# The passage to the sorted stage: count, weight fetches, last eviction and six sorting DMAs moved

## The chip, the cores and the metric

One Trainium2 chip, one core. The metric is the device time of one execution in microseconds. The engines TensorE (PE), VectorE (DVE), ScalarE (ACT), GpSimd (POOL) and SyncE (SP) each run their own queue of instructions in program order and meet only at semaphores; a `wait_ge` holds back all that stands behind it on its engine.

## The reference

The input x holds 32 sequences of 256 tokens with 128 features, all fp32. One layer of two halves is computed, each with a residual and a layer norm:

```python
xp = x @ in_proj_w.T + in_proj_b;  x1, x2 = split(xp)           # 256 channels each
u = silu(causal depthwise conv of 4 taps over x1, + conv_b)
h = dA * h + dB * u_t;  y = sum_n(C * h)                        # state space, 16 states a channel
x = layernorm(x + (y * silu(x2)) @ out_proj_w.T + out_proj_b)
h = layernorm(x) * gamma + beta
shared = silu(h @ q(sw1).T) @ q(sw2).T                          # q: ternary weights
probs = softmax(h @ router_w.T);  e = argmax(probs)             # 8 experts, one for each token
routed = max(probs) * (silu(h @ q(ew1[e]).T) @ q(ew2[e]).T)
out = layernorm(x + shared + routed)
```

## The kernel before

The 8192 tokens are cut into 16 blocks of 512 and into 64 tiles of 128. Four stages follow each other. Convolution and state space come first, up to about 146 us. The gating stage then runs over the blocks k = 0 to 15: TensorE projects block k (`project`), VectorE takes the moments of its rows (`moments`, ending in `var_a`), GpSimd raises these to the power -1/2 (`root`, line 1282, called `kk(k)` here), VectorE computes the router's logits with the result (`shift_and_logits`, line 1088), and ScalarE evicts the normalised rows from PSUM (`normalise`, line 649). PSUM banks 2 and 3 hold the output tiles of an even block, 4 and 5 those of an odd one.

Beside this the tokens are routed, in three batches of blocks: 0 to 4, 5 to 9 and 10 to 15 (20, 20 and 24 tiles). Routing a batch takes 29 small stages on VectorE (`route(b, s)`, s = 0 to 28). Stages 0 to 5 find each token's expert; TensorE then counts the tokens of each expert (`count`, line 456); stages 6 to 22 give every token its place; stages 23 to 27 list the pages; TensorE spreads that list over the partitions (`spread_queue`, line 463); stage 28 stores it. GpSimd writes the rows of a batch, sorted by expert, to DRAM with one indirect DMA for each tile (`sort_rows`, line 1303), after `widths` (line 1287) has filled in a column. The sorted rows form pages of 128 tokens, each of one expert.

The sorted stage runs over 71 positions j, one page each. SyncE loads page j (line 323). Pages 0 to 12 need batch 0 sorted, pages 13 to 32 batch 1, pages 33 to 70 batch 2:

```python
if j == FIRST[b]:                                    # FIRST = (0, 13, 33); line 313
    sp.wait_ge(S[f"scat{b}"], 16 * TB * ROUTE[b])    # all sorting DMAs of batch b
```

TensorE transposes pages in groups of four (`turn(g)`, line 479); `turn(0)` stands ahead of `project(15)`, and `turn(j // 4 + 1)` behind `up(j)` for j = 0, 4, 8, ..., so that `turn(3)`, pages 12 to 15, stands at j = 8. ScalarE evicts them (`keep_h`). `up(j)` multiplies a page by the shared weights (line 506) and by its expert's (line 509); ScalarE applies silu (`hidden(j)`, line 703); `down(j)` multiplies again (lines 520, 523). VectorE adds the parts (`add_shared`, line 1142, `add_routed`, line 1148), takes moments (lines 1156, 1163), works out a root with some steps for every few pages, and copies the expert's weights for position j + 4 into one of four buffers (`fetch`, line 1113); `fetch(j)` waits for `down(j - 4)`, and every fourth one loads registers first. ScalarE finishes the rows (`finish`, line 711) and GpSimd scatters them to the output (`scatter`, line 1320), one indirect DMA a page.

VectorE does stages 0 to 5 of batch 2 between the last block and position 0, and the later ones between the operations of the first positions, at the four places m = 0 to 3 of each position, by `in_between(j, m)`. Of GpSimd's queue around the change: for each k comes `root(k)`, then sorting DMAs of batch 0 (k = 7 to 11, four each) or of batch 1 (k = 12, 13, 14, three each); behind the loop the last eleven of batch 1, `widths(2)`, the 24 of batch 2, and the scatters.

Of the kernel before, what the change touches and what calls it, by code (L numbers as in the profile page):

```python
# [24 lines left out]
NBLK = TOK // BLK  # L25
# [15 lines left out]
NPOS = NT + NE - 1  # L41
# [8 lines left out]
WS = 4  # L50
# [11 lines left out]
def build(nc, xT, in_wT, in_w_nat, in_b, conv_w, conv_b, a_log, b_par, c_par, log_dt, out_wT, out_w_nat, out_b,  # L62
# [4 lines left out]
    with ExitStack() as ctx:  # L67
# [262 lines left out]
        def _(pe):  # L330
# [182 lines left out]
            def down(j):  # L513
                pe.wait_ge(S["d_act"], j + 1)
                if D_PREV[j] >= 0:
                    pe.wait_ge(S["d_f"], D_PREV[j] + 1)
                if D_BANK[j] == 6:
                    pe.wait_ge(S["r_dve"], r_at(NB - 1, 28))
                for h in range(FH):
                    mm(bank[D_BANK[j]][:, 0:DM], hs[j % 4][:, h * P:(h + 1) * P], w2T[:, h * P:(h + 1) * P],  # L520
                       start=(h == 0), stop=(h == FH - 1))
                for h in range(FH):
                    last = mm(bank[D_BANK[j]][:, DM:2 * DM], hs[j % 4][:, FF + h * P:FF + (h + 1) * P],  # L523
                              ws[j % WS][:, 1, h * P:(h + 1) * P], start=(h == 0), stop=(h == FH - 1))
                last.then_inc(S["d_o"], 1)
# [3 lines left out]
            pe.wait_ge(S["c_lg"], NBLK - 1)  # L529
            for j in range(NPOS + 2):  # L530
                if j == 2:
                    pe.wait_ge(S["c_z"], NT)
                    pe.wait_ge(S["c_lg"], NBLK)
                if j < NPOS:
                    up(j)
                if j % LOAD == 0 and j // LOAD + 1 < NG:
                    turn(j // LOAD + 1)
                if j == 1:
                    count(NB - 1)
                if j >= 2:  # L540
                    down(j - 2)
                if j == 8:
                    spread_queue(NB - 1)

# [2 lines left out]
        def _(act):  # L547
# [95 lines left out]
            def normalise(k):  # L643
                act.wait_ge(S["c_lg"], k + 1)
                if k == 7:
                    act.wait_ge(S["w_sub"], 2 * WC)
                for j in range(TB):
                    t = TB * k + j
                    af(z_rows[:, t, 0:DM], out_tile(k, j), ACT.Copy, scale=kk[:, t:t + 1]).then_inc(S["c_z"], 1)  # L649
# [31 lines left out]
            for k in range(NBLK):  # L681
# [12 lines left out]
                        exponentials(b)  # L694
                if k < 3 or 4 <= k < 9:
                    scale_rows(k)
            normalise(NBLK - 1)

            def hidden(j):
                act.wait_ge(S["d_up"], j + 1)  # L700
                if j >= 4:
                    act.wait_ge(S["d_o"], j - 3)
                af(hs[j % 4], bank[2 + j % 3][:, :], ACT.Silu).then_inc(S["d_act"], 1)  # L703
# [10 lines left out]
            for j in range(F_AT[-1] + 1):  # L714
                if j < NPOS:
                    hidden(j)
                    if j % LOAD == 0 and j // LOAD + 1 < NG:
                        keep_h(j // LOAD + 1)
                if j == 1:
                    exponentials(NB - 1)  # L720
                for t in range(NPOS):
                    if F_AT[t] == j:
                        finish(t)
# [3 lines left out]
        def _(dve):  # L727
# [326 lines left out]
            def beside(k, m):  # L1054
                at = 2 * (NP - W_AT) + 3 * k + (2, 6, 10).index(m) if m in (2, 6, 10) else 6 * WC
                if at < 6 * WC:
                    prepare_weights(at)
                for b in range(NB - 1):
                    g = 14 * (k - R_BLK[b + 1]) + m
                    if 0 <= g <= 5:  # L1060
                        route(b, g)
                    elif 17 <= g <= 38:
                        route(b, g - 11)
                    elif g == 45:
                        route(b, 28)
# [17 lines left out]
            def shift_and_logits(k):  # L1083
                dve.wait_ge(S["c_k"], k + 1)
                cols = slice(TB * k, TB * (k + 1))
                at = 1024 + 1024 * (k % 2)
                raw = banks[:, at:at + 1024].rearrange("p (n x) -> p n x", n=2)[:, :, 0:2 * XW]
                v.tensor_tensor(logits[:, :, cols].rearrange("p e (n j) -> p n j e", n=2),  # L1088
                                raw.rearrange("p n (j w) -> p n j w", j=2)[:, :, :, DM:XW],
                                kk[:, cols].rearrange("p (n j a) -> p n j a", n=2, a=1).broadcast_to([P, 2, 2, NE]), ALU.mult)\  # L1090
                    .then_inc(S["c_lg"], 1)
                beside(k, 12)
                beside(k, 13)
# [9 lines left out]
            def fetch(j):  # L1103
                if j % LOAD == 0:
                    for b in range(NB):
                        if j <= FIRST[b] < j + LOAD:
                            dve.wait_ge(S["r_dve"], r_at(b, 28))
                    dve.load(at_regs, weights_at[0:1, j:j + LOAD])
                at = dve.snap(at_regs[j % LOAD], min_val=0, max_val=(NE - 1) * FF)
                if j >= WS:  # L1110
                    dve.wait_ge(S["d_o"], j - WS + 1)
                routed = u_reg[:, FF:FF + 2 * GW].rearrange("p (m x) -> p m x", m=2)
                v.tensor_copy(ws[j % WS], routed[:, :, bass.ds(at, FF)]).then_inc(S["d_w"], 1)  # L1113
# [6 lines left out]
            for k in range(NBLK):  # L1120
                if k + 1 < NBLK:
                    gate_mul(k + 1)
                beside(k, 0)
                if k == NBLK - 1:
                    dve.wait_ge(S["w_c"], 9)
                    for j in range(WS):
                        fetch(j)
                moments(k)
                if k + 3 < NBLK:
                    gather(k + 3, 0)  # L1130
                beside(k, 10)
                if k + 3 < NBLK:
                    gather(k + 3, 1)
                beside(k, 11)
                shift_and_logits(k)

            def add_shared(j):
                g, m = divmod(j, LOAD)
                dve.wait_ge(S["d_o"], j + 1)
                if j >= FR:  # L1140
                    dve.wait_ge(S["d_y"], j - FR + 1)
                v.scalar_tensor_tensor(out=fb[j % FR], in0=zs[j % ZN][:, 0:DM], scalar=zs[j % ZN][:, DM + 2:DM + 3],  # L1142
                                       in1=bank[D_BANK[j]][:, 0:DM], op0=ALU.mult, op1=ALU.add).then_inc(S["d_f1"], 1)

            def add_routed(j):
                g, m = divmod(j, LOAD)
                dve.wait_ge(S["d_f1"], j + 1)
                v.scalar_tensor_tensor(out=fb[j % FR], in0=bank[D_BANK[j]][:, DM:2 * DM],
                                       scalar=zs[j % ZN][:, DM + 1:DM + 2], in1=fb[j % FR], op0=ALU.mult,
# [41 lines left out]
                route(NB - 1, stage)  # L1191

            def in_between(j, m):
                stage = 6 + 4 * j + m
                if stage <= 27:
                    route(NB - 1, stage)
                elif j == 9 and m == 2:
                    route(NB - 1, 28)
                for n in range(NR - 1):
                    rate = 1 if n < NR - 2 else 2  # L1200
                    for step in range(rate * (4 * (j - ROOTS[n + 1]) + m - 3), rate * (4 * (j - ROOTS[n + 1]) + m - 2)):
                        if 0 <= step <= RT_STEPS:
                            row_root(n, step)
# [21 lines left out]
        def _(pool):  # L1225
# [70 lines left out]
            def sort_rows(b, first, last):  # L1296
                if first == 0:
                    pool.wait_ge(S["r_dve"], r_at(b, 22))
                    pool.wait_ge(S["r_sinv"], b + 1)
                    pool.wait_ge(S["c_z"], R_TILE[b + 1])  # L1300
                    pool.wait_ge(S["r_cst"], 13)
                for t in range(R_TILE[b] + first, R_TILE[b] + last):
                    g.indirect_dma_start(sorted_rows, bass.IndirectOffsetOnAxis(ap=slot[:, t:t + 1], axis=0),  # L1303
                                         z_rows[:, t, :], None).then_inc(S[f"scat{b}"], 16)

            for k in range(NBLK):
                root(k)
                if k == WC:
                    row_numbers()
                for b in range(NB - 1):  # L1310
                    if k == R_BLK[b + 1]:
                        widths(b)
                if 7 <= k < 12:
                    sort_rows(0, 4 * (k - 7), 4 * (k - 6))
                elif 12 <= k < NBLK - 1:
                    sort_rows(1, 3 * (k - 12), 3 * (k - 11))

            def scatter(j):
                pool.wait_ge(S["d_y"], j + 1)
                g.indirect_dma_start(out, bass.IndirectOffsetOnAxis(ap=zs[j % ZN][:, DM:DM + 1].bitcast(I32), axis=0),  # L1320
                                     yt[j % YR], None).then_inc(S[f"d_sc{j % YR}"], 16)

            sort_rows(1, 9, 20)
            widths(2)
            sort_rows(2, 0, 24)
            for j in range(NPOS):
# [9 lines left out]
    return 2 + b * sum(R_STEPS) + sum(R_STEPS[:s + 1]) + more  # L1336


D_BANK = [(5, 7)[j % 2] if j < 10 else 5 + j % 3 for j in range(NPOS)]
D_PREV = [max((i for i in range(j) if D_BANK[i] == D_BANK[j]), default=-1) for j in range(NPOS)]  # L1340
RT_STEPS = 12
TURN_AT = 5
# [43 lines left out]
```

## Time and profile before

| | us |
|---|---|
| median of 3 runs (lowest, highest) | 414.49 (414.34, 415.38) |
| the profiled execution | 413.38 |
| its span, first to last instruction | 411.5 |
| TensorE busy in the span | 343.2 (83%) |
| VectorE busy | 321.2 (78%) |
| ScalarE busy | 252.8 (61%) |
| GpSimd busy | 215.2 (52%) |

The granted clock of TensorE is 0.944 of 2.4 GHz in the mean. The busy times are sums over stages with different limits: the convolution is paced by VectorE, the state space by TensorE, the passage to the sorted stage by several engines in turn, the sorted stage by TensorE. The times of the rows below count from the start of the span. In them a matmul's duration is that of one pass through a pipeline: four in a row start 0.11 us apart, and the next group starts before the last one's modelled end.

### The profile page before, as it was taken

The page shows a single profiled execution, that of the slowest core. Times are in us where ns is not written, and L with a number is a line of the kernel's source. Part 1 is how long each engine was busy: PE and PEld are TensorE (multiplying, and loading weights), DVE is VectorE, ACT ScalarE, POOL GpSimd, SP SyncE. Part 2 cuts the span into 40 slices and gives each one's busy share as a digit, 9 for nine tenths or more (in the row PEclk, how much of TensorE's full clock was granted, in tenths as well). Part 3 has the DMA queues.
Part 4 walks back from the last instruction along what each step waited for, and adds up shares of the span by engine and source line. Part 5 has one row for each costly group of instructions (what it writes and reads, how often), then busy time and mean ns, then how long its engine had stood idle before and what let it go on. Part 6 is the DMA issues. An engine that isn't in the chain of part 4 may idle for free.

```text
span 411.5 us, 8345 instructions
## 1 busy us (share of the span) xinstructions
PE 343.2 (83%) x2621; PEld 255.9 (62%) x2621; DVE 321.2 (78%) x1076; ACT 252.8 (61%) x488; POOL 215.2 (52%) x227
## 2 busy tenths in 40 slices
PE   3849999549999989999875975899999999999900
PEld 1314433114444457787753865799999999999900
DVE  7999999947787789889766853977777777888850
ACT  5949999945545558788635626235656556567520
POOL 3226575642110002242888787777777754556771
PEclk9969999959999999999999796999999999999975
DMA  4116654229340012121221151233333322211110
GB/s 108 51 43 129 116 110 103 77 91 292 156 170 2 2 39 65 52 64 40 93 68 49 47 112 54 64 90 85 81 98 89 93 67 76 77 53 46 53 52 19
DMA packets 46972, 32.65 MB, mean 79 GB/s; under 512 B 26721, under 2 KB 39777, under 8 KB 46929
## 3 DMA queue, kind: packets, MB, share of 16 engines
q1 hardware_dynamic: 41168, 18.07, 19.0%
q0 software_dynamic: 5184, 13.78, 9.5%
q8 instruction: 21, 0.34, 0.4%
q10 hardware_dynamic: 576, 0.27, 0.3%
q14 instruction: 23, 0.18, 0.1%
HBM read 16.23 MB, written 13.77 MB: 73 GB/s over the span
## 4 chain that ended last, share of the span: by engine, by line
PE 54%; DVE 25%; POOL 12%; issue 5%; ACT 1%; DMA 1%; SPq 0%; POOLq 0%; DVEq 0%; ACTq 0%
DVE work L785 9%; PE bank L509 7%; PE bank L520 7%; PE bank L523 7%; PE bank L506 7%; POOL sorted_rows L1303 7%; PE bank L367 6%; PE bank L385 5%; DVE u_reg L807 4%; PE bank L428 4%; PE bank L396 4%; PE bank L448 3%; POOL kk L1282 2%; PE bank L446 2%; PE bank L479 2%
## 5 line engine op out<-in xcount | busy, mean ns | idle before, releaser
L1320 POOL DMA_INDIRECT out<-u_reg,e_reg x71 | 69.1, 973 | 36.3 <-ACT u_reg L711 24.1
L703 ACT ACTIVATE u_reg<-bank 128x512 f32<-128x512 f32 x71 | 42.4, 598 | 60.6 <-PE bank L509 59.4
L1303 POOL DMA_INDIRECT sorted_rows<-t_reg,slot x64 | 66.3, 1036 | 19.8 <-issue 17.8
L1246 POOL TENSOR_TENSOR work<-work 128x512 f32<-128x512 f32 x32 | 40.9, 1301 | 40.7 <-DVE work L785 29.2
L1282 POOL TENSOR_TENSOR kk<-var_a,half_neg 128x4 f32<-128x4 f32 x16 | 16.5, 1032 | 64.2 <-DVE var_a L1079 63.9
L509 PE MATMUL bank<-u_reg 128*128 128x128 f32 x284 | 44.8, 281 | 2.1 <-DVE u_reg L1113 2.1
L506 PE MATMUL bank<-u_reg 128*128 128x128 f32 x284 | 43.8, 277 | 1.7 <-ACT t_reg L649 1.7
L1142 DVE SCALAR_TENSOR_TENSOR u_reg<-e_reg,bank 128x128 f32<-128x128 f32 x71 | 24.6, 346 | 24.5 <-PE bank L523 23.0
L520 PE MATMUL bank<-u_reg 128*128 128x128 f32 x284 | 43.6, 276 | 0.0
L523 PE MATMUL bank<-u_reg 128*128 128x128 f32 x284 | 43.3, 275 | 0.0
L344 PE MATMUL bank<-work,w_in 128*128 128x512 f32 x64 | 34.2, 659 | 10.1 <-DVE work L785 9.5
L448 PE MATMUL bank<-w_ext,work 128*128 128x136 f32 x256 | 41.7, 287 | 0.0
L509 PEld LDWEIGHTS bank<-u_reg 128*128 128x128 f32 x284 | 37.8, 194 | 2.7 <-DVE u_reg L1113 2.6
L506 PEld LDWEIGHTS bank<-u_reg 128*128 128x128 f32 x284 | 38.0, 194 | 1.9 <-issue 1.8
L520 PEld LDWEIGHTS bank<-u_reg 128*128 128x128 f32 x284 | 37.7, 193 | 0.2 <-issue 0.2
L523 PEld LDWEIGHTS bank<-u_reg 128*128 128x128 f32 x284 | 37.4, 192 | 0.0
L1113 DVE COPY u_reg<-u_reg 128x512 f32 x71 | 31.1, 441 | 7.6 <-issue 6.3
L448 PEld LDWEIGHTS bank<-w_ext,work 128*128 128x128 f32 x256 | 36.1, 198 | 0.0
L711 ACT ACTIVATE u_reg<-u_reg,late 128x128 f32<-128x128 f32 x71 | 33.1, 485 | 4.7 <-DVE late L1187 4.7
L446 PE MATMUL bank<-x_ext,e_reg 128*128 128x136 f32 x128 | 27.1, 295 | 10.2 <-DVE work L908 5.1
L649 ACT ACTIVATE t_reg<-bank,kk 128x128 f32<-128x128 f32 x64 | 18.2, 370 | 26.0 <-DVE logits L1088 26.0
L616 ACT ACTIVATE u_reg<-bank 128x512 f32<-128x512 f32 x32 | 17.4, 595 | 24.5 <-PE bank L396 24.5
(198 smaller groups left out, 756.5 us busy)
## 6 DMA issues: line engine op xcount, KB each, us to landing
work<-xT SPq DMA_DIRECT2D x32, 256.0 KB, 2.8
sorted_rows<-o_reg POOLq DMA_DIRECT2D x6, 786.0 KB, 4.5
e_reg<-sorted_rows SPq DMA_DIRECT2D x71, 65.5 KB
out<-u_reg,e_reg POOLq DMA_INDIRECT x71, 2.2
t_reg<-t_reg SPq DMA_DIRECT2D x8, 128.0 KB, 3.4
work<-ew SPq DMA_DIRECT2D x8, 128.0 KB, 4.3
t_reg<-ew SPq DMA_DIRECT2D x1, 1024.0 KB, 9.2
sorted_rows<-t_reg,slot POOLq DMA_INDIRECT x64, 2.5
```

Of the source, the lines that this page charges most:

```text
L344: mm(bank[2 * (k % 2) + h][:, :], w_in[:, h * P:(h + 1) * P], xT_sb[k % 2], start=True, stop=True).then_inc(S["a_x1"], 1)
L446: mm(out_tile(k, j), xb[k % 3][:, cols], x_ext[:, :], start=True, stop=False)
L448: last = mm(out_tile(k, j), yT[k % 3][h][:, cols], w_ext[:, h, :], start=False, stop=(h == NH - 1))
L506: mm(bank[2 + j % 3][:, h * P:(h + 1) * P], w1T[:, h * P:(h + 1) * P], moving, start=True, stop=True)
L509: last = mm(bank[2 + j % 3][:, FF + h * P:FF + (h + 1) * P], ws[j % WS][:, 0, h * P:(h + 1) * P], moving, start=True, stop=True)
L520: mm(bank[D_BANK[j]][:, 0:DM], hs[j % 4][:, h * P:(h + 1) * P], w2T[:, h * P:(h + 1) * P], start=(h == 0), stop=(h == FH - 1))
L523: last = mm(bank[D_BANK[j]][:, DM:2 * DM], hs[j % 4][:, FF + h * P:FF + (h + 1) * P], ws[j % WS][:, 1, h * P:(h + 1) * P], start=(h == 0), ...
L703: af(hs[j % 4], bank[2 + j % 3][:, :], ACT.Silu).then_inc(S["d_act"], 1)
L785: v.scalar_tensor_tensor(out=av, in0=x1p[k % 2][h][:, :, tap:tap + SEQ], scalar=conv_w_sb[:, h, tap:tap + 1], in1=prev, op0=ALU.mult, op1= ...
L1246: g.tensor_tensor(acc[k % 3][h], acc[k % 3][h], tmp[h], ALU.add).then_inc(S["a_add"], 1)
L1303: g.indirect_dma_start(sorted_rows, bass.IndirectOffsetOnAxis(ap=slot[:, t:t + 1], axis=0), z_rows[:, t, :], None).then_inc(S[f"scat{b}"], 16)
L1320: g.indirect_dma_start(out, bass.IndirectOffsetOnAxis(ap=zs[j % ZN][:, DM:DM + 1].bitcast(I32), axis=0), yt[j % YR], None).then_inc(S[f"d_ ...
```

## The change

Five moves, all around the end of the gating stage; nothing is computed differently. TensorE runs `down(0)` ahead of its wait for the last block's eviction and logits, and the count of batch 2 behind `down(1)` (j = 3) instead of behind `up(1)`. For that the two banks of the first ten positions change places, so that `down(0)` writes bank 7. ScalarE evicts the last block behind `hidden(0)`, and takes batch 2's exponentials behind `hidden(3)` instead of `hidden(1)`. VectorE makes the first four weight fetches ahead of block 14's logits, instead of ahead of block 15's moments, and routing stages 6 to 27 of batch 2 lie one position later each: 6 to 9 in position 1, ..., 26 and 27 in position 6. GpSimd issues six sorting DMAs of batch 1 behind `root(15)`, instead of three behind `root(13)` and three behind `root(14)`, so that 17 stand in a row there.

```diff
--- before.py
+++ after.py
@@ -529,16 +529,17 @@
             pe.wait_ge(S["c_lg"], NBLK - 1)
             for j in range(NPOS + 2):
                 if j == 2:
+                    down(0)
                     pe.wait_ge(S["c_z"], NT)
                     pe.wait_ge(S["c_lg"], NBLK)
                 if j < NPOS:
                     up(j)
                 if j % LOAD == 0 and j // LOAD + 1 < NG:
                     turn(j // LOAD + 1)
-                if j == 1:
+                if j >= 3:
+                    down(j - 2)
+                if j == 3:
                     count(NB - 1)
-                if j >= 2:
-                    down(j - 2)
                 if j == 8:
                     spread_queue(NB - 1)
 
@@ -694,7 +695,6 @@
                         exponentials(b)
                 if k < 3 or 4 <= k < 9:
                     scale_rows(k)
-            normalise(NBLK - 1)
 
             def hidden(j):
                 act.wait_ge(S["d_up"], j + 1)
@@ -714,9 +714,11 @@
             for j in range(F_AT[-1] + 1):
                 if j < NPOS:
                     hidden(j)
+                    if j == 0:
+                        normalise(NBLK - 1)
                     if j % LOAD == 0 and j // LOAD + 1 < NG:
                         keep_h(j // LOAD + 1)
-                if j == 1:
+                if j == 3:
                     exponentials(NB - 1)
                 for t in range(NPOS):
                     if F_AT[t] == j:
@@ -1121,10 +1123,6 @@
                 if k + 1 < NBLK:
                     gate_mul(k + 1)
                 beside(k, 0)
-                if k == NBLK - 1:
-                    dve.wait_ge(S["w_c"], 9)
-                    for j in range(WS):
-                        fetch(j)
                 moments(k)
                 if k + 3 < NBLK:
                     gather(k + 3, 0)
@@ -1132,6 +1130,10 @@
                 if k + 3 < NBLK:
                     gather(k + 3, 1)
                 beside(k, 11)
+                if k == NBLK - 2:
+                    dve.wait_ge(S["w_c"], 9)
+                    for j in range(WS):
+                        fetch(j)
                 shift_and_logits(k)
 
             def add_shared(j):
@@ -1191,8 +1193,8 @@
                 route(NB - 1, stage)
 
             def in_between(j, m):
-                stage = 6 + 4 * j + m
-                if stage <= 27:
+                stage = 2 + 4 * j + m
+                if 6 <= stage <= 27:
                     route(NB - 1, stage)
                 elif j == 9 and m == 2:
                     route(NB - 1, 28)
@@ -1312,15 +1314,15 @@
                         widths(b)
                 if 7 <= k < 12:
                     sort_rows(0, 4 * (k - 7), 4 * (k - 6))
-                elif 12 <= k < NBLK - 1:
-                    sort_rows(1, 3 * (k - 12), 3 * (k - 11))
+                elif k == 12:
+                    sort_rows(1, 0, 3)
 
             def scatter(j):
                 pool.wait_ge(S["d_y"], j + 1)
                 g.indirect_dma_start(out, bass.IndirectOffsetOnAxis(ap=zs[j % ZN][:, DM:DM + 1].bitcast(I32), axis=0),
                                      yt[j % YR], None).then_inc(S[f"d_sc{j % YR}"], 16)
 
-            sort_rows(1, 9, 20)
+            sort_rows(1, 3, 20)
             widths(2)
             sort_rows(2, 0, 24)
             for j in range(NPOS):
@@ -1336,7 +1338,7 @@
     return 2 + b * sum(R_STEPS) + sum(R_STEPS[:s + 1]) + more
 
 
-D_BANK = [(5, 7)[j % 2] if j < 10 else 5 + j % 3 for j in range(NPOS)]
+D_BANK = [(7, 5)[j % 2] if j < 10 else 5 + j % 3 for j in range(NPOS)]
 D_PREV = [max((i for i in range(j) if D_BANK[i] == D_BANK[j]), default=-1) for j in range(NPOS)]
 RT_STEPS = 12
 TURN_AT = 5
```

## Rows read from the trace of the kernel before

**Rows 1.** Page of the profile, part 4: the chain that ended last, by engine.
```profile
PE 54%; DVE 25%; POOL 12%; issue 5%; ACT 1%; DMA 1%; SPq 0%; POOLq 0%; DVEq 0%; ACTq 0%
```

**Rows 2.** Busy time by stretch: us, engines' busy us (instructions), granted clock, DMA share, GB/s.
```profile
227.02:232.00 4.98, 4.98 (x22) 4.98 (x23) 4.98 (x34) 3.13 (x5) 3.68 (x4) 0.51 0.12 41
...
251.57:256.50 4.93, 4.93 (x23) 4.93 (x24) 0.00 (x0) 2.83 (x4) 3.73 (x4) 0.57 0.18 57
...
269.73:391.00 121.27, 121.26 (x1079) 120.90 (x1077) 95.57 (x455) 71.91 (x142) 81.11 (x84) 1.00 0.28 75
```

**Rows 3.** GpSimd in order of time: start, us, engine, line, operation, tiles, [idle before].
```profile
235.94 1.04 POOL L1282 TENSOR_TENSOR kk<-var_a,half_neg 128x4 f32<-128x4 f32 x1
...
244.35 1.09 POOL L1303 DMA_INDIRECT sorted_rows<-t_reg,slot  x1 [0.30 <-issue]
...
246.76 1.04 POOL L1282 TENSOR_TENSOR kk<-var_a,half_neg 128x4 f32<-128x4 f32 x1
...
248.00 1.03 POOL L1303 DMA_INDIRECT sorted_rows<-t_reg,slot  x1 [0.20 <-issue]
...
260.83 0.96 POOL L1303 DMA_INDIRECT sorted_rows<-t_reg,slot  x1 [0.30 <-issue]
...
297.10 0.96 POOL L1303 DMA_INDIRECT sorted_rows<-t_reg,slot  x1 [0.31 <-issue]
...
373.17 0.96 POOL L1320 DMA_INDIRECT out<-u_reg,e_reg  x1 [0.60 <-ACT u_reg L711]
```

**Rows 4.** SyncE's queue in order of time: issues of pages 3, 13 and 15.
```profile
237.46 0.33 SPq L323 DMA_DIRECT2D e_reg<-sorted_rows  x1
...
263.49 0.33 SPq L323 DMA_DIRECT2D e_reg<-sorted_rows  x1
...
264.62 0.33 SPq L323 DMA_DIRECT2D e_reg<-sorted_rows  x1
```

**Rows 5.** TensorE in order of time, same columns; weight loads left out.
```profile
227.02 0.79 PE L446 MATMUL bank<-x_ext,e_reg 128*128 128x136 f32 x2 [4.84 <-DVE work L908]
...
239.45 0.33 PE L479 MATMUL bank<-ident,e_reg 128*128 128x128 f32 x1 [0.17 <-DMA e_reg<-sorted_rows]
...
242.05 0.63 PE L448 MATMUL bank<-w_ext,work 128*128 128x136 f32 x4
...
251.57 1.01 PE L456 MATMUL bank<-o_reg,late 128*128 128x192 f32 x2 [4.77 <-DVE o_reg L955]
...
269.73 0.60 PE L479 MATMUL bank<-ident,e_reg 128*128 128x128 f32 x4
...
270.61 0.61 PE L523 MATMUL bank<-u_reg 128*128 128x128 f32 x4
...
271.06 0.60 PE L463 MATMUL bank<-o_reg,late 128*128 128x256 f32 x2
...
308.52 0.60 PE L479 MATMUL bank<-ident,e_reg 128*128 128x128 f32 x4
```

**Rows 6.** VectorE in order of time, same columns, 239 to 270 us.
```profile
239.52 0.23 DVE L1079 TENSOR_SCALAR var_a<-mv 128x4 f32<-128x4 f32 x1
...
243.69 1.58 DVE L1113 COPY u_reg<-u_reg 128x512 f32 x4 [0.62 <-issue]
...
245.19 0.88 DVE L1070 BATCH_NORM_STATS2 stats<-bank 128x6 f32<-128x128 f32 x4
...
251.16 0.36 DVE L955 TENSOR_TENSOR o_reg<-late,o_reg 128x192 f32<-128x192 f32 x1
...
256.68 0.35 DVE L1142 SCALAR_TENSOR_TENSOR u_reg<-e_reg,bank 128x128 f32<-128x128 f32 x1 [5.17 <-PE bank L523]
...
268.70 0.43 DVE L1113 COPY u_reg<-u_reg 128x512 f32 x1
...
269.04 0.34 DVE L1142 SCALAR_TENSOR_TENSOR u_reg<-e_reg,bank 128x128 f32<-128x128 f32 x1
...
269.96 0.28 DVE L1037 TENSOR_SCALAR o_reg<-ident,o_reg 128x128 f32<-128x128 f32 x1
```

## The prediction

> **What bounds the kernel now.** I read the chain that ended last first. By engine it is TensorE for 54%, VectorE 25% and GpSimd 12% [rows 1]; GpSimd's part is its sorting DMAs in the passage, just ahead of the last stage, in which it is TensorE. Then the busy time by stretch: from 269.73 to 391.00 us TensorE is busy for 121.26 of 121.27 us at the full granted clock [rows 2], and GpSimd's scatters, back to back from 373.17 us [rows 3], close the run. So whatever shifts TensorE at 269.73 us shifts the end by as much: nothing behind it has idle time to give back. That instant is `turn(3)`, the transposes of pages 12 to 15 [rows 5]. The question is when the changed kernel gets past `turn(3)`.
>
> Then I read each engine's instructions from 235 to 272 us, in order of time. TensorE stood still for 4.77 us before the count of the last batch, waiting for VectorE's first routing steps [rows 5]. This is the hole the change closes. The same view of GpSimd shows the second thing: from `kk(13)` at 235.94 us to the end of batch 1's sorting at 261.79 us it hardly rests, and each sorting DMA takes 1.28 us from start to start (248.00 to 260.83 is ten steps) [rows 3]. SyncE's DMA view shows why this matters: page 13 is the first that waits for all 20 sorting DMAs of batch 1; it is issued at 263.49 us, 1.70 us after the last of them left GpSimd, and page 15 at 264.62 us [rows 4]. Page 3 was issued at 237.46 us and transposed at 239.45 us, when TensorE was waiting for it, so a page needs 2.0 us [rows 4, 5]. Page 15 was thus there at 266.6 us, and its transpose, the last of the four that start at 269.73 us, came at 270.06 us: batch 1's pages have a slack of 3.4 us, no more.
>
> **The change part by part.**
> GpSimd first. `kk(13)` ends at 236.98 us as before [rows 3]. Three sorting DMAs no longer follow it, so `kk(14)` waits only for VectorE's `var_a` of block 14, which ends at 239.74 us [rows 6]: GpSimd rests 2.8 us and is done with `kk(14)` at 240.85 us. VectorE then makes the four fetches: 0.6 us for loading registers and 1.50 us for four copies (243.69 to 245.19 us) [rows 6], so 239.74 + 2.1 = 241.9 us. They now stand ahead of block 14's logits, which thus come 1.0 us later than their `kk` allows, yet 0.95 us earlier than before. The wait ahead of them, for the ninth kept weight block, is met: ScalarE has it ahead of `normalise(13)`, which `project(15)` needed for its start at 239.7 us. Block 15's moments no longer stand behind the fetches but behind `project(15)`, whose last matmuls run from 242.05 to 242.68 us [rows 5]; from their start to that of `kk(15)` it is 1.57 us (245.19 to 246.76) [rows 3, 6], so `kk(15)` starts at 244.3 us instead of 246.76: **2.47 us earlier**, after another 3.4 us of rest on GpSimd.
>
> Now the price of that. Behind `root(15)` stand 17 sorting DMAs of batch 1 instead of 11. The last of them ended at 261.79 us; it now ends at 261.79 - 2.47 + 6 x 1.28 = **267.0 us, 5.2 us later**. Everything queued behind it moves with it: SyncE's pages 13 to 15 (and all later ones in its queue), `widths(2)`, the sorting of batch 2 and the scatters. Page 15 is issued at 269.8 us and is there at 271.8 us; its transpose starts there instead of at 270.06 us. With 0.1 us for a transpose at half clock, `down(6)` comes **1.9 us later** than before. The bounds of this term: a pitch of 1.26 (0.96 and the gap of 0.30) for all 17 gives 1.6, six steps longer by 0.13 us (below) give 2.7.
>
> TensorE's side. `up(0)`, `turn(1)`, `up(1)` run about 0.9 us earlier, `down(0)` follows without a wait (its `hidden(0)` is done while `up(1)` runs; into the bank of index 7, free since the weights were turned), and the last `normalise`, though behind `hidden(0)` now, starts at about 245.8 us, when its `kk` is there. The count no longer holds anything: VectorE ends its first six routing steps 4.76 us after `kk(15)` starts (246.76 to 251.52) [rows 3, 6], so at 249.05 us, and TensorE reaches the count later than that. VectorE then starts position 0 at 249.1 instead of 256.68 us, and from there to the fetch for position 8 it took 12.45 us (256.68 to 269.13) [rows 6]; the shifted stages put no more work into that stretch. So `up(8)` is done by about 261.5 us, **some 8 us ahead** of before. But `turn(3)` stands next in TensorE's order, and its pages are there only at 271.8 us. The whole lead is waited away, and with it everything the other parts may cost ahead of this place: the exponentials and their two table loads behind `hidden(3)`, the copies, the swapped banks. They cost nothing as long as this wait of about 10 us covers them; without it, the next to come would be VectorE with its 12.45 us for five positions, 2.5 us each, against the 1.8 us of TensorE's 16 matmuls a position (four groups of 0.45, 270.61 to 271.06) [rows 5].
>
> Two costs follow the wait. First, routing stage 27 of the last batch moved from position 5 to position 6. `spread_queue` comes right after `down(6)` in TensorE's order and needs stage 27; VectorE's stages 26 and 27 now stand behind `add_shared(6)`, which needs `down(6)`. From `add_shared` to the end of stage 27 it is 1.20 us (269.04 to 270.24) [rows 6]; before, `spread_queue` started 0.16 us ahead of the modelled end of `down(6)` (270.61 + 0.61 against 271.06) [rows 5]. With about 0.1 us for two handovers that is **1.45 us** of TensorE, with nothing beside it; the bounds are 1.2 and 1.7.
>
> Second, the clock. After the 4.77 us of idle time ahead of 251.57 us the granted clock was 0.57 over the next 4.93 us, in which TensorE was always busy; after the 4.84 us ahead of 227.02 us it was 0.51 over 4.98 us [rows 2, 5]. That is the level of 1.2 GHz for most of it, and costs 0.43 x 4.93 = 2.1 us and 0.49 x 4.98 = 2.4 us of work. These two losses vanish or stay as they are: the first lies ahead of `turn(3)` and brings nothing, the second is not touched. But the new wait is twice as long and must bring a third one, right behind `turn(3)`: `down(6)`, `spread_queue`, `up(9)`. I take **2.1 us**, the nearer row; with `down(6)` alone at the lower level it is 0.9 (two groups of 0.45 us at half speed), with the longer of the two stretches and a little more it is 2.8.
>
> Batch 2 pays nothing further. Its last sorting DMA started at 297.10 us [rows 3]; by the same 0.96 + 1.70 + 1.13 + 2.0 us page 35 was there at 302.9 us and was turned after 308.52 us [rows 5], a slack of 5.6 us, against a shift of GpSimd of 5.2 us at most, while TensorE itself moves back. The scatters start later too, but GpSimd catches up at 1.26 us a page against TensorE's 1.94 (20 positions from 269.73 to 308.52 us) [rows 5] long before 373 us.
>
> The sum: 1.9 + 1.45 + 2.1 = **5.45 us**. The profiled execution took 413.38 us (span 411.5 us), so 418.8 us for it; it lies 1.1 us under the median of the runs, 414.49 us. The prediction is for the median: **419.9 us**.
>
> **A rule weighed against a row.** The sorting DMA at 244.35 us, which lay beside the four copies from 243.69 to 245.27 us, took 1.09 us against 0.96 for its like [rows 3, 6]: 0.13 us more. Six fetches (positions 4 to 9) lie beside the 17 sorting DMAs, so 0.8 us at most by that row, which the pitch of 1.28 mostly holds already. The Trainium skill, "SBUF — State Buffer", section "SBUF: two separate sides", says that such a copy of fp32 from SBUF to SBUF shuts GpSimd out from writing its DMAs' descriptors for as long as it runs. By that rule a copy of 0.43 us could cost all of its length, which is the third rival.
>
> **The rivals.**
> *The clock stays up.* If the granted clock is back at its upper level by `down(6)`, the term of 2.1 us falls away: 414.49 + 1.9 + 1.45 = 417.8 us. Against it: two idle stretches of half the length both brought the lower level [rows 2].
> *The pages come in time*, the rival on the other side: TensorE's lead of 8 us becomes real, less 1.45 us for `spread_queue`: 414.5 - 6.5 = 408.0 us, faster. It decides at the pitch of the sorting DMAs: to come out even with a kept clock, page 15 would have to be there about 1.45 us earlier than its turn was before, at 268.6 us, hence 245.5 + 16 p + 0.96 + 1.70 + 1.13 + 2.0 = 268.6, p = 1.08 us; for the whole lead p = 0.6. The DMA itself takes 0.96 us and the gap of 0.30 us stands ahead of nearly all of them, contended or not; so it is unlikely, and with the clock down even p = 0.96 is no gain.
> *The sorts grow longer.* Each of six fetches holds a sorting DMA for its full 0.43 us: +2.6 us, 422.5 us. For it: 1.09 against 0.96 [rows 3]; against it: that is 0.13 and not 0.43.
> *It does not bring `kk(15)` forward*, if `project(15)` or the fetches come later than reckoned: each us there is one more at the end, up to 2.47: 422.4 us; it lies with the third in size.
>
> **How the numbers follow.** Forecast (418.7 to 421.2): 0.62. Clock kept (416.8 to 418.7): 0.17. Longer sorts or a later `kk(15)` (421.2 to 424): 0.10. Pages in time: 0.06. Something between that leaves the time within 0.3%: 0.05. A measurement of this kernel can tell about 0.3% (1.2 us) from no change. The range 416.8 to 422.0 us leaves out the fast cases and the upper part of the long ones. Slower 0.89, same 0.05, faster 0.06.
>
> **What would show it.** In the changed profile: `kk(15)` at about 244.3 us; a rest of GpSimd ahead of `kk(14)` and `kk(15)` and 17 sorting DMAs in a row to about 267 us; page 13 issued near 268.7 us; TensorE idle from about 261 us, released in `turn(3)` by the page DMA at about 271.8 us; then a granted clock near 0.5 and a gap ahead of `spread_queue` released by VectorE's stage 27. Wrong would be a `turn(3)` without a wait for the page, or one before 268 us.

## The result and the profile after

The changed kernel takes **420.69 us** (median of 4 runs, 419.86 to 422.49) against 414.41 us before: a ratio of 1.016, interval 1.0112 to 1.0208. Run again beside the last experiment it took 420.48 us, ratio 1.0141 (1.0114 to 1.0168). The profiled execution took 419.89 us, its span is 418.1 us instead of 411.5: 6.6 us to be found. The two traces run level up to the moved work, `kk(13)` starting at 236.01 us against 235.94 [rows 3].

GpSimd after the change, in order of time (start, us, engine, line, operation, tiles, idle time before). Lines past 532 have moved by up to two; 1284 is `root`, 1305 the sorting DMA, 1289 `widths`:

```profile
236.01 1.04 POOL L1284 TENSOR_TENSOR kk<-var_a,half_neg 128x4 f32<-128x4 f32 x1
239.84 1.01 POOL L1284 TENSOR_TENSOR kk<-var_a,half_neg 128x4 f32<-128x4 f32 x1 [2.79 <-DVE var_a L1081]
244.52 1.01 POOL L1284 TENSOR_TENSOR kk<-var_a,half_neg 128x4 f32<-128x4 f32 x1 [3.67 <-DVE var_a L1081]
245.71 1.03 POOL L1305 DMA_INDIRECT sorted_rows<-t_reg,slot  x1 [0.18 <-issue]
247.04 0.96 POOL L1305 DMA_INDIRECT sorted_rows<-t_reg,slot  x1 [0.31 <-issue]
...
265.98 0.96 POOL L1305 DMA_INDIRECT sorted_rows<-t_reg,slot  x1 [0.30 <-issue]
266.95 4.23 POOL L1289 TENSOR_TENSOR t_reg<-o_reg,half_pos 128x24 f32<-128x24 f32 x1
```

The rests ahead of `kk(14)` and `kk(15)` are 2.79 and 3.67 us. `kk(15)` starts 2.24 us earlier than before, and the last of the 17 sorting DMAs ends at 266.94 us instead of 261.79 [rows 3]. Sixteen steps from 245.71 to 265.98 us make 1.27 us each.

SyncE's issues of pages 13 and 15:

```profile
268.70 0.33 SPq L323 DMA_DIRECT2D e_reg<-sorted_rows  x1
...
269.84 0.33 SPq L323 DMA_DIRECT2D e_reg<-sorted_rows  x1
```

Both come 5.2 us later than before [rows 4].

TensorE (463 is `spread_queue`, 479 a transpose of a page, 520 and 523 the halves of `down`, 506 and 509 those of `up`):

```profile
245.93 0.61 PE L520 MATMUL bank<-u_reg 128*128 128x128 f32 x4
...
249.79 0.49 PE L456 MATMUL bank<-o_reg,late 128*128 128x192 f32 x2
...
260.24 0.71 PE L509 MATMUL bank<-u_reg 128*128 128x128 f32 x4 [1.00 <-DVE u_reg L1115]
260.79 0.27 PE L479 MATMUL bank<-ident,e_reg 128*128 128x128 f32 x1
270.56 0.47 PE L479 MATMUL bank<-ident,e_reg 128*128 128x128 f32 x1 [9.49 <-DMA e_reg<-sorted_rows]
271.19 0.95 PE L479 MATMUL bank<-ident,e_reg 128*128 128x128 f32 x2 [0.15 <-DMA e_reg<-sorted_rows]
271.93 1.06 PE L520 MATMUL bank<-u_reg 128*128 128x128 f32 x4
272.78 1.06 PE L523 MATMUL bank<-u_reg 128*128 128x128 f32 x4
275.14 1.22 PE L463 MATMUL bank<-o_reg,late 128*128 128x256 f32 x2 [1.30 <-DVE o_reg L1039]
276.15 1.06 PE L506 MATMUL bank<-u_reg 128*128 128x128 f32 x4
...
279.57 0.86 PE L506 MATMUL bank<-u_reg 128*128 128x128 f32 x4
```

The passage does what the change says. `down(0)` runs at 245.93 us, the count at 249.79 us without a wait, and `up(8)` is done 8.9 us ahead of before: `turn(3)` begins at 260.79 instead of 269.73 us [rows 5]. There TensorE transposes page 12 and stands for 9.49 us until page 13 is in. `down(6)` follows at 271.93 us; before it was at 270.17, 0.44 ahead of its second half [rows 5]. Then comes a gap of 1.30 us, released by VectorE's stage 27, and groups of four matmuls take 0.85 us from start to start until 279.57 us, instead of 0.45.

Busy time by stretch, with the granted clock as the third number from the end:

```profile
270.56:279.57 9.01, 7.56 (x30) 6.50 (x30) 1.84 (x9) 1.37 (x2) 6.45 (x7) 0.50 0.46 108
279.57:396.00 116.43, 116.42 (x1035) 116.21 (x1035) 91.44 (x437) 68.88 (x137) 75.63 (x78) 1.00 0.26 73
```

The clock is at half, 1.2 GHz, over these 9.0 us and through about half a microsecond more (the first half of `up(10)` at 279.57 us takes 0.69 us to the next start and not 0.45), and full from there to 396 us. VectorE over the same time (1115 is a fetch, 1144 `add_shared`, 1038 and 1039 stage 27):

```profile
240.81 1.43 DVE L1115 COPY u_reg<-u_reg 128x512 f32 x4 [1.04 <-issue]
...
243.00 0.89 DVE L1072 BATCH_NORM_STATS2 stats<-bank 128x6 f32<-128x128 f32 x4 [0.64 <-PE bank L448]
...
249.15 0.34 DVE L1144 SCALAR_TENSOR_TENSOR u_reg<-e_reg,bank 128x128 f32<-128x128 f32 x1
...
273.88 0.35 DVE L1144 SCALAR_TENSOR_TENSOR u_reg<-e_reg,bank 128x128 f32<-128x128 f32 x1 [11.62 <-PE bank L523]
...
274.81 0.28 DVE L1039 TENSOR_SCALAR o_reg<-ident,o_reg 128x128 f32<-128x128 f32 x1
```

The chain of waits names the links between engines, start and us:

```profile
265.98 2.51 DMA sorted_rows<-t_reg,slot
...
269.27 1.87 DMA e_reg<-sorted_rows
...
271.19 0.95 PE bank L479 x2
```

From the last sorting DMA to its landing, from the load of a page to its landing, then the transposes: between GpSimd and TensorE stands only SyncE's issuing of pages 13 and 14, 0.8 us.

So the 6.6 us are: 1.76 us for the pages (271.93 - 270.17), 1.5 us for the gap (at this clock `spread_queue` could have started 0.85 us after 272.78, and started at 275.14), and 3.26 us for the clock: `down(6)` 0.81, `spread_queue` 0.58, `up(9)` and `down(7)` 1.63, the first half of `up(10)` 0.24 us above what the same groups take at 0.45 us. Together 6.5 us.

### The profile page after: what moved, and what is told of

It is laid out like the page before. It is cut to its first block and busy times, and to the rows that moved or that the text cites. A ratio compares the mean times of both kernels' runs of the same rounds, so it can differ in the third digit from the quotient of the medians.

```text
span 418.1 us, 8345 instructions
## 1 busy us (share of the span) xinstructions
PE 346.3 (83%) x2621; PEld 257.5 (62%) x2621; DVE 320.4 (77%) x1076; ACT 253.1 (61%) x488; POOL 213.4 (51%) x227
## 5 line engine op out<-in xcount | busy, mean ns | idle before, releaser
L1305 POOL DMA_INDIRECT sorted_rows<-t_reg,slot x64 | 65.2, 1018 | 19.1 <-issue 18.8
L509 PE MATMUL bank<-u_reg 128*128 128x128 f32 x284 | 44.8, 281 | 1.0 <-DVE u_reg L1115 1.0
L506 PE MATMUL bank<-u_reg 128*128 128x128 f32 x284 | 44.2, 279 | 0.7 <-issue 0.7
L520 PE MATMUL bank<-u_reg 128*128 128x128 f32 x284 | 44.3, 279 | 0.0
L523 PE MATMUL bank<-u_reg 128*128 128x128 f32 x284 | 44.2, 279 | 0.0
L506 PEld LDWEIGHTS bank<-u_reg 128*128 128x128 f32 x284 | 38.4, 196 | 1.2 <-issue 0.8
L509 PEld LDWEIGHTS bank<-u_reg 128*128 128x128 f32 x284 | 37.8, 194 | 1.3 <-DVE u_reg L1115 1.2
L520 PEld LDWEIGHTS bank<-u_reg 128*128 128x128 f32 x284 | 38.3, 196 | 0.2 <-issue 0.2
L523 PEld LDWEIGHTS bank<-u_reg 128*128 128x128 f32 x284 | 38.3, 196 | 0.0
L367 PE MATMUL bank<-u_reg,e_reg 64*32 64x256 f32 x256 | 23.7, 468 | 10.2 <-DVE u_reg L809 10.2
```

The source lines that it names most:

```text
L506: mm(bank[2 + j % 3][:, h * P:(h + 1) * P], w1T[:, h * P:(h + 1) * P], moving, start=True, stop=True)
L509: last = mm(bank[2 + j % 3][:, FF + h * P:FF + (h + 1) * P], ws[j % WS][:, 0, h * P:(h + 1) * P], moving, start=True, stop=True)
```

## The experiments

**Are the six sorting DMAs the cause?** Once put back into the changed kernel, once moved alone in the kernel before. The traces of the runs below differ by up to 1.8 us at `kk(13)` already (235.68 to 237.51 us), ahead of everything moved; a time counted "from `kk(13)`" leaves that out.

```diff
-                elif k == 12:
-                    sort_rows(1, 0, 3)
+                elif 12 <= k < NBLK - 1:
+                    sort_rows(1, 3 * (k - 12), 3 * (k - 11))
...
-            sort_rows(1, 3, 20)
+            sort_rows(1, 9, 20)
```

> The changed kernel with the six sorting DMAs where they were (three behind root(13), three behind root(14)). Theory A, the sorting of batch 1 sets turn(3): kk(15) starts at about 246.8 us and the last sorting DMA of batch 1 ends at 261.8 us, both as before the change; page 15 is transposed at about 266.7 us; TensorE reaches turn(3) at about 263 us and waits some 3.5 us there. down(6) comes 3.4 us ahead of the kernel before, the gap ahead of spread_queue takes 1.5 us back: 412.5 us, if so short a wait leaves the clock up, 415.8 us if the granted clock falls as in the changed kernel (3.3 us). Theory B, the loss lies in the other moves (shifted routing stages, eviction behind hidden(0), later exponentials): 418 us or more.

Measured: 414.65 us (12 runs), ratio 1.0007 (0.9991 to 1.0022): level with the kernel before, and 6 us faster than the changed one. TensorE is at `turn(3)` at 263.30 us, as reckoned, and `down(6)` comes at 266.62 us, 3.55 us ahead of before. TensorE of this kernel:

```profile
265.28 0.33 PE L479 MATMUL bank<-ident,e_reg 128*128 128x128 f32 x1 [1.71 <-DMA e_reg<-sorted_rows]
...
266.62 1.06 PE L520 MATMUL bank<-u_reg 128*128 128x128 f32 x4
...
269.83 1.22 PE L463 MATMUL bank<-o_reg,late 128*128 128x256 f32 x2 [1.30 <-DVE o_reg L1039]
...
273.19 0.61 PE L523 MATMUL bank<-u_reg 128*128 128x128 f32 x4
```

But even this short wait brings the lower clock (a group takes 0.85 us until 272.6 us), and the gap ahead of `spread_queue` is there again. The 3.55 us are given back: 1.5 for the gap, and 2.4 for the clock, counted by groups as above. Of the two times given for theory A the one with the fallen clock holds, less about a microsecond. Theory B falls.

The other way round, `sort_rows` as in the change, all else as before:

> The kernel before with only the six sorting DMAs moved behind root(15). Theory A: kk(15) at about 244.7 us, the last sorting DMA of batch 1 ends at 267.2 us, TensorE reaches turn(3) near 267.5 us and waits about 4 us for pages 13 to 15, which are turned at 272 us. No gap ahead of spread_queue. 416.3 us if the clock stays up, up to 419.6 us if it falls. Theory B, the sorting DMAs are off the path: the earlier kk(15) is gained, 412.4 us.

Measured: 418.82 us, ratio 1.0085 (1.0061 to 1.0109), inside theory A's span. `kk(15)` starts at 246.09 us and not at 244.7, since this trace is 1.6 us late at `kk(13)` (237.51 us); from there it lies 2.2 us earlier than before, as expected. TensorE waits 3.28 us for page 13; `spread_queue` follows `down(6)` with no gap, at half clock:

```profile
272.26 0.48 PE L479 MATMUL bank<-ident,e_reg 128*128 128x128 f32 x1 [3.28 <-DMA e_reg<-sorted_rows]
...
273.73 1.06 PE L520 MATMUL bank<-u_reg 128*128 128x128 f32 x4
...
275.44 1.06 PE L463 MATMUL bank<-o_reg,late 128*128 128x256 f32 x2
```

So the six sorting DMAs alone make the kernel before slower by 3.5 us by the ratio, 4.4 us by the medians, and all the other moves without them come out level: what they gain ahead of `turn(3)` goes into the remaining wait, the gap and the clock.

**What is the gap ahead of `spread_queue` worth?**

```diff
-                if j == 8:
+                if j == 9:
                     spread_queue(NB - 1)
```

> The changed kernel with spread_queue of batch 2 behind down(7) (j = 9) instead of down(6). Theory A, it stands still for VectorE's stage 27: the gap of 1.5 us ahead of it is filled by up(9) and down(7). 1.5 us less than the changed kernel, 419.2 us, if the clock rises that much earlier; 0.75 us less, 419.9 us, if it rises at the same time, since the work in the gap then runs at half speed. Theory B, the gap only hides other waiting: 420.7 us.

Measured: 417.58 us, ratio 1.008 (1.006 to 1.01), that is 3.1 us less than the changed kernel, twice what the gap itself lasts. TensorE right behind `down(6)`:

```profile
273.63 1.06 PE L523 MATMUL bank<-u_reg 128*128 128x128 f32 x4
274.49 0.78 PE L506 MATMUL bank<-u_reg 128*128 128x128 f32 x4
275.10 0.61 PE L509 MATMUL bank<-u_reg 128*128 128x128 f32 x4
...
276.44 0.60 PE L463 MATMUL bank<-o_reg,late 128*128 128x256 f32 x2
```

The groups are at 0.45 us again from 275.1 us on, in the first half of `up(9)`. In the changed kernel that took to the first half of `up(10)`. Neither theory had that: the gap's time is saved, and the clock rises earlier too.

**Is the slow stretch the clock's?** The wait for the pages is filled with 42 products that nothing reads (two instructions each in the trace). The added `wait_ge` keeps them off a bank that VectorE still reads; TensorE doesn't stand for it.

```diff
+                if j == 8:
+                    pe.wait_ge(S["r_dve"], r_at(NB - 1, 7))
+                    for n in range(42):
+                        mm(bank[6][:, 384:512], ident[:, :], ident[:, :], start=True, stop=True)
                 if j % LOAD == 0 and j // LOAD + 1 < NG:
```

> The changed kernel with 42 products of the identity with itself ahead of turn(3), about 9.4 us at the full clock, whose results nothing reads. They lie in the time in which TensorE waits for pages 13 to 15. Theory A, the slow stretch behind the wait is the clock's: page 15 is still turned at about 271.7 us, the granted clock stays at 1.0 and the matmuls behind it take 0.45 us a group: 3.3 us less than the changed kernel, 417.4 us; the gap ahead of spread_queue stays at 1.5 us. Theory B, the matmuls behind the wait are slow for another reason: 420.7 us.

Measured: 416.69 us, ratio 1.007 (1.0043 to 1.0097), 4.0 us less than the changed kernel with more work in it. TensorE of this kernel:

```profile
260.19 9.54 PE L540 MATMUL bank<-ident 128*128 128x128 f32 x84
269.57 0.65 PE L479 MATMUL bank<-ident,e_reg 128*128 128x128 f32 x2
270.83 0.64 PE L479 MATMUL bank<-ident,e_reg 128*128 128x128 f32 x2 [0.60 <-DMA e_reg<-sorted_rows]
271.31 0.62 PE L520 MATMUL bank<-u_reg 128*128 128x128 f32 x4
...
273.79 0.70 PE L463 MATMUL bank<-o_reg,late 128*128 128x256 f32 x2 [1.42 <-DVE o_reg L1043]
```

The pages come no earlier than the 0.6 us by which its `kk(15)` lies ahead of that of the changed kernel, and the gap is there, but the groups behind it take 0.45 us. Theory A holds: from `kk(13)` (235.68 and 236.01 us) to the end the two traces differ by 3.3 us, as reckoned. That the medians differ by 4.0 us says no more, as the six runs spread from 416.29 to 419.28 us.

With both edits:

> The changed kernel with both: the 42 products that nothing reads ahead of turn(3), and spread_queue behind down(7). Taking the gap out alone saved 3.1 us, twice its length of 1.5 us. Theory A, the gap itself is worth 1.5 us and the rest was the clock's, which rose earlier without it: with the clock kept up there is only 1.5 us to save, 416.7 (the run with the products alone) less 1.5, 415.2 us; what is left over the kernel before is the wait for page 15, 1.8 us less what the runs vary. Theory B, the gap is worth 3.1 us by itself: 413.6 us.

Measured: 415.32 us, ratio 1.0043 (1.0020 to 1.0066), 1.4 us less than with the products alone. With the clock kept up, the gap is worth its own length; theory A holds. What is left over the kernel before, 1.2 us, is the late page. The changed kernel was run beside it:

> The changed kernel itself, beside the run before on the same chip: 420.7 us by its first runs (419.9 to 422.5), the same chain of waits: turn(3) for page 15, then spread_queue for stage 27, then matmuls at the lower clock.

It gave the 420.48 us told above, with a wait of 9.23 us for the page and the gap of 1.30 us.

**Can the lead be kept?** Both costs out first: the sorting DMAs back, and `spread_queue` at j = 9.

> The changed kernel with both costs taken out as far as one move each can: the six sorting DMAs where they were, and spread_queue of batch 2 behind down(7). Theory A: a wait of 2 to 3.5 us for page 15 in turn(3) stays, no gap behind it, and a shorter stretch at the lower clock: 414.6 (the run with the sorts back alone) less 1.5 to 3.1 us, 411.5 to 413.1 us. Theory B, what is left is set by something else, VectorE's stages or the scatters: 414.5 us.

Measured: 412.09 us, ratio 0.9949 (0.9928 to 0.997): faster than before, as theory A has it. In its trace 1.90 us of waiting for page 13 are left. Then `turn(g)` from g = 2 on is placed two positions later:

```diff
-                if j % LOAD == 0 and j // LOAD + 1 < NG:
+                if j % LOAD == (0 if j < LOAD else 2) and j // LOAD + 1 < NG:
                     turn(j // LOAD + 1)
...
-                    if j % LOAD == 0 and j // LOAD + 1 < NG:
+                    if j % LOAD == (0 if j < LOAD else 2) and j // LOAD + 1 < NG:
                         keep_h(j // LOAD + 1)
```

> The run before this, and each turn from turn(2) on (with ScalarE's keep_h) two positions later: turn(3) behind up(10) instead of up(8), still two positions ahead of up(12), its first user. Theory A: TensorE reaches turn(3) some 4 us later than in the run with the sorts back, at about 267 us, when page 15 is there at 266.6 us. No wait, no lower clock, and the lead of 6.4 us (turn(3) reached at 263.3 us there instead of 269.7) goes to the end: 408.0 us, 407 to 409.5. Theory B, another wait takes its place (batch 2's pages in turn(8), keep_h ahead of up(12), VectorE): 411 us or more.

Measured: **409.16 us**, ratio 0.9888 (0.9868 to 0.9907), the fastest version: 1.1% under the kernel before, 2.7% under the changed one. `turn(3)` has no wait any more; TensorE:

```profile
268.57 0.60 PE L479 MATMUL bank<-ident,e_reg 128*128 128x128 f32 x4
...
273.25 0.68 PE L520 MATMUL bank<-u_reg 128*128 128x128 f32 x4 [0.45 <-DVE weights_at L1044]
```

One small wait took its place: `down(10)`, the first into bank 6, for VectorE's stage 28 (line 1044). `turn(4)`, which stood ahead of it, now comes two positions later. This explains 0.45 of the 1.2 us that are missing to 408.0. The trace had also lost 0.75 us against that of before by `kk(13)` (236.69 against 235.94 us), ahead of everything moved; whether the other runs share that stays open.

The same later turns with the 17 sorting DMAs in a row:

> The changed kernel with its 17 sorting DMAs in a row, spread_queue behind down(7), and each turn from turn(2) on two positions later. Theory A: page 15 still comes at about 271.7 us and is waited for, but TensorE has done up(9), down(7), spread_queue and up(10) by then, 4 us of work, and waits about 5 us instead of 9.5: 417.5 (the run with spread_queue later) less 4.0 us, 413.5 us. Theory B, GpSimd's lateness costs at other places too (batch 2's pages, scatters): 415 us or more.

Measured: 415.37 us, ratio 1.0023 (1.0005 to 1.0041), 1.9 us above what theory A gave and within what theory B gave (415 us or more). The wait itself is as reckoned, 5.06 us, but the later pages trickle in, `down(10)` waits for stage 28, and the lower clock lasts some 6.4 us behind the wait instead of 3.4 in the run with `spread_queue` later (below):

```profile
271.37 0.48 PE L479 MATMUL bank<-ident,e_reg 128*128 128x128 f32 x1 [5.06 <-DMA e_reg<-sorted_rows]
272.11 0.47 PE L479 MATMUL bank<-ident,e_reg 128*128 128x128 f32 x1 [0.27 <-DMA e_reg<-sorted_rows]
273.13 0.48 PE L479 MATMUL bank<-ident,e_reg 128*128 128x128 f32 x1 [0.54 <-DMA e_reg<-sorted_rows]
...
279.73 0.68 PE L520 MATMUL bank<-u_reg 128*128 128x128 f32 x4 [0.51 <-DVE weights_at L1044]
```

Theory B has the number, but its reason isn't seen: from 280 to 390 us TensorE is never short of work, as busy by stretch shows:

```profile
280.00:390.00 110.00, 110.00 (x979) 109.53 (x978) 86.09 (x408) 66.15 (x131) 74.65 (x78) 1.00 0.28 77
```

And the later turns alone, in the kernel before:

> The kernel before with each turn from turn(2) on two positions later and nothing else. There turn(3) waits for nothing, so Theory A expects no change: 414.4 us. If the later turns are worth something by themselves (Theory B), it is 413 us or less.

Measured: 414.06 us, ratio 1.0006 (0.9990 to 1.0023): no difference, as expected; `down(10)` waits 0.45 us for stage 28 here too. The place of `turn(3)` matters only once TensorE comes early.

## Why the prediction was right, and where not

The direction, the place and the chain held: 419.9 us was predicted, 420.69 measured.

- **GpSimd's term held.** `kk(15)` was to start at 244.3 us and started at 244.52; the last sorting DMA was to end at 267.0 and ended at 266.94; page 13 was to be issued at 268.7 and was at 268.70. The late `down(6)` was put at 1.9 us and is 1.76. The runs with the DMAs put back and moved alone show the cause, and the chain of waits names it.
- **The lead held.** Done with `up(8)` at about 261.5 us was predicted; TensorE is at `turn(3)` at 260.79. VectorE began position 0 at 249.15 us against 249.1. All of it was waited away.
- **The gap held**, 1.5 us against 1.45.
- **The step that failed is the term for the clock.** It was put at 2.1 us, with bounds of 0.9 to 2.8, and is 3.26 us in the trace; the run with the products gives 3.3 us from `kk(13)` on. In the rows it came from [rows 2] TensorE was busy throughout, and the half clock lasted 4.2 and 4.9 us (0.43 x 4.93 and 0.49 x 4.98, divided by a half). Here the prediction's own second cost, the gap, stood in the middle, and the half clock lasted about 9.5 us. The prediction added the two costs; the runs speak against that. The gap is worth 1.4 us with the clock up and 3.1 us with it down by the medians, each uncertain by 1.5 to 2 us. From `kk(13)` on, the traces say 2.1 us (the two runs with products) and 4.0 us (the changed kernel and the one with `spread_queue` later, whose `kk(13)` starts at 237.15 us); of the 4.0, 2.3 are the clock's, counted by groups. These are single traces, and why a longer stretch goes with the gap stays open.
- **That the time came so close is in part luck.** The three terms are 6.5 us in the trace and not 5.45. The clock's lies beyond its own bounds; the time stayed within the range because the range reached 2.1 us above the forecast, to cover other terms.
- **Smaller misses.** Block 15's moments started at 243.00 us and not at about 242.7, since `project(15)` came 0.3 us later behind the first pages. Loading the registers for the fetches took 1.04 us and not 0.6 (the idle time at 240.81 us); as VectorE waited for `project(15)` anyhow, it cost nothing. The pitch was 1.27 us and not 1.28.

**The rule weighed.** The Trainium skill, "SBUF — State Buffer", section "SBUF: two separate sides", says that GpSimd can't write its DMAs' descriptors while VectorE runs a copy of fp32 from SBUF to SBUF, as the fetches are. Six copies at their whole length would have made 2.6 us. In this trace they took no time: all of the 17 sorting DMAs but the first take 0.95 or 0.96 us (247.04 to 265.98 us), with six fetches beside them. But that was luck of their places: none of the 17 began with more than 0.10 us of a fetch still to run. In the run with the DMAs moved alone two began 0.10 us into a fetch of 0.43 us (259.89 and 267.68 us), and took 0.2 us longer than their like:

```profile
259.99 1.17 POOL L1303 DMA_INDIRECT sorted_rows<-t_reg,slot  x1 [0.31 <-issue]
...
267.78 1.15 POOL L1303 DMA_INDIRECT sorted_rows<-t_reg,slot  x1 [0.30 <-issue]
```

In three further runs (sorting DMAs back; both costs out; later turns) the one that began 0.08 us into the four copies took 1.17 or 1.18 us. So the rule shows in these rows, if not for the whole length of a copy, and the 1.09 us of before [rows 3], beside the same four copies, fits it. The most that was lost beside one fetch is 0.32 of 0.42 us (a DMA of 1.28 us at 262.77 us, later turns with 17 sorts).

Of the rivals, "the pages come in time" fell with the pitch of 1.27 us, far from 1.08; "the clock stays up" fell in every run with a wait of 1.7 us or more for a page, but could be made true by filling the wait. "The sorts grow longer" took no time here, as told above, and of "it does not bring `kk(15)` forward" 0.2 us came true (2.24 us earlier and not 2.47).

## What to carry to other kernels

Work moved behind a wait leaves its old place empty: six DMAs of 1.27 us went behind two waits of GpSimd, which then rested where it had worked, and the last of them ended 5.2 us later. Before moving work out of the way, follow who needs its last piece and what slack that one has: here it was 3.4 us, and a lead of 9 us brought nothing, and 2 us with both costs out, until the reader was moved as well. TensorE's wait for its pages cost twice, once itself and once at the clock behind it, and in these traces a second small gap within that stretch cost more than its length.

## What was not expected of the hardware

The lower clock came after waits in `turn(3)` as short as 1.71 us (the run with the sorting DMAs back) with single transposes around them. The length of one wait alone doesn't tell: in the kernel before, TensorE waited 1.67 us ahead of `up(0)` (244.34 us), and the groups behind that took 0.45 us.

The lower clock also lasted differently. Worked out from the mean granted clock of the stretch from the first matmul behind the wait, it is 3.4, 3.4, 6.3 and 6.4 us in the four traces without a gap ahead of `spread_queue` (spread later; back and spread; sorts alone; later turns with 17 sorts), and 6.8, 9.5 and 10.3 us in the three with one (sorts back, and the changed kernel twice). In both pairs that differ by the gap alone it is longer with the gap: 9.5 and 10.3 against 3.4 us, and 6.8 against 3.4 us. Why the length differs within either kind stays open, and so does how much of the difference is that of single executions.
